# Graph attention scores on one Trainium2 core: queries kept in SBUF, nodes told apart by binary digits, one scan for the block maxima

**Profiler page.** How to read it: one execution, slowest core, us unless ns; L and a number is a source line. 1 busy time by engine, 2 the same in 40 slices (tenths; PEclk the granted TensorE clock), 3 DMA queues, 4 the chain that set the end, 5 groups by cost and what they waited for, 6 DMA issues and landing times. The chain is left out here.

```text
span 7072.4 us, 83051 instructions
## 1 busy us (share of the span) xinstructions
PE 4557.1 (64%) x21361; PEld 3100.9 (44%) x21362; DVE 3579.9 (51%) x7884; ACT 1588.9 (22%) x3893; POOL 4728.7 (67%) x4602
## 2 busy tenths in 40 slices
PE   3000688888766666668888855555557777876554
PEld 2000466666434444446657633333334444544433
DVE  9940355555448888888884433223224443343223
ACT  1000466666433333322225400000000000000000
POOL 3877777777647777764442167767767776776775
PEclk6555799999876666679999977777779888997676
DMA  2112222222156666654430055555556663444333
GB/s 71 36 47 54 63 71 72 72 72 73 32 167 204 204 203 205 204 175 121 120 89 14 24 159 162 163 152 161 162 146 196 203 193 123 144 151 116 102 101 95
DMA packets 470814, 870.43 MB, mean 123 GB/s; under 512 B 147824, under 2 KB 305739, under 8 KB 464094
## 3 DMA queue, kind: packets, MB, share of 16 engines
q0 software_dynamic: 231584, 622.89, 31.2%
q1 hardware_dynamic: 239038, 245.17, 10.7%
HBM read 707.70 MB, written 160.03 MB: 123 GB/s over the span
## 5 line engine op out<-in xcount | busy, mean ns | idle before, releaser
L1435 POOL DMA_INDIRECT p_rows<-table,idx_s x1320 | 1289.2, 977 | 574.5 <-issue 379.1
L1480 PE MATMUL p_psA<-p_rows,p_hot 128*128 128x256 bf16 (+1 forms) x4840 | 914.7, 354 | 744.5 <-DMA p_rows<-table,idx_s 565.5
L1480 PEld LDWEIGHTS p_psA<-p_rows,p_hot 128*128 128x128 bf16 (+1 forms) x4840 | 628.1, 135 | 1005.1 <-issue 861.2
L564 POOL DMA_INDIRECT rec_s<-p_rec_out,p_row_s x416 | 485.4, 1167 | 221.3 <-issue 126.5
L1690 POOL DMA_INDIRECT p_kg<-kv_table,p_at x440 | 447.9, 1018 | 211.0 <-issue 113.4
L653 PE MATMUL p_psW<-p_wf,p_upto 128*128 128x256 f32 x1760 | 482.6, 435 | 131.5 <-DVE p_upto L802 130.4
L583 POOL DMA_INDIRECT p_space<-h_table,p_space x440 | 477.6, 1085 | 134.1 <-issue 134.1
L1791 DVE TENSOR_REDUCE p_best<-p_psM 128x8 f32<-128x1024 f32 x440 | 536.1, 1218 | 45.7 <-PE p_psM L1710 45.4
L1435 POOL DMA_INDIRECT p_rows<-rel_table,edge_d x440 | 429.9, 977 | 180.3 <-issue 127.7
L1255 POOL DMA_INDIRECT p_rows<-rel_table,edge_d x440 | 434.3, 987 | 161.5 <-issue 132.3
L388 POOL DMA_INDIRECT rec_d<-edge_d,norm x416 | 405.7, 975 | 154.1 <-issue 126.2
(11 more groups left out here) (331 smaller groups left out, 8831.2 us busy)
## 6 DMA issues: line engine op xcount, KB each, us to landing
v_sorted<-p_kg SPq DMA_DIRECT2D x110, 512.0 KB, 3.8
p_val<-v_sorted SPq DMA_DIRECT2D x110, 512.0 KB
rel_table<-p_o SPq DMA_DIRECT2D x50, 1024.0 KB, 4.4
p_rows<-table,idx_s POOLq DMA_INDIRECT x1320
p_space<-rec_s SPq DMA_DIRECT2D x110, 136.0 KB, 2.1
p_rows<-rel_table,edge_d POOLq DMA_INDIRECT x880
p_rec_out<-edge_attr SPq DMA_DIRECT2D x103, 128.0 KB, 2.3
table<-p_o SPq DMA_DIRECT2D x50, 192.0 KB
```

Source lines behind the costliest of these rows:

```text
L564: pool.indirect_dma_start(g.rec_s_rows, bass.IndirectOffsetOnAxis(ap=row_s[:, n * U + u:n * U + u + 1], axis=0), rec_out[q][:, u, :], None ...
L1435: pool.indirect_dma_start(rows[q][:, u, :], None, table, bass.IndirectOffsetOnAxis(ap=idx(n * U + u), axis=0))\
L1480: step = pe.matmul(psA[:, bass.ds(at[u], D)], hot[q][:, u, :], rows[q][:, u, c * D:(c + 1) * D], start=False, stop=(c == terms - 1), skip_ ...
```

**Starting point.**

| | us |
|---|---|
| median of three runs | 7088.62 |
| profiled execution, device time | 7074.18 |
| its span | 7072.4 |
| PE busy in the span (64%) | 4557.1 |
| DVE busy (51%) | 3579.9 |
| POOL busy (67%) | 4728.7 |
| ACT busy (22%) | 1588.9 |

**Task.**

```python
Q = (h @ Wq).reshape(n, H, HD)          # n = 3125, H = 8, HD = 32
K = (h @ Wk).reshape(n, H, HD)
V = (h @ Wv).reshape(n, H, HD)
score = jnp.einsum('ehd,ehd->eh', K[src], Q[dst]) / np.sqrt(HD) + edge_bias
m = jax.ops.segment_max(score, dst, num_segments=n)
ex = jnp.exp(score - m[dst])
denom = jax.ops.segment_sum(ex, dst, num_segments=n)
attn = ex / denom[dst]
out = jax.ops.segment_sum(attn[:, :, None] * V[src], dst, num_segments=n)
return out.reshape(n, DIM) @ Wp + bp
```

**Modification.** The queries no longer go to HBM. `linear` gets `cut_into`: its last 256 columns are cut by DVE into three bf16 parts that stay in SBUF (`q_parts`). In `score_pass` a group has 4 indirect DMAs in place of 8. The queries of a group's edges are made by PE: `turn_hot` transposes the mask that tells which node an edge points to, ACT copies it (`copy_hot`), `expand` multiplies it by the block's three query parts (12 products of 256 columns), and ACT copies the result to SBUF (`copy_queries`). The product of K and Q moves from DVE to POOL, in place on that copy.

The mask `cold` is gone. Each edge's score parts are joined by 14 more columns, the 7 binary digits of its place in the block and their complements. The matrix `choose` has ones for the parts and -1e30 for each digit that a node does not have, so that one product of 38 rows gives the score where edge and node belong together and a very negative number elsewhere.

The maxima of each tile are kept (`best`) and are merged at the end by one scan over the tiles for each head, and 25 copies that read two registers each. The counts add up in PSUM for the whole pass. The loops are written out in full (`unrolled`), with constant waits. `Digits` takes the place of `Choosers`: POOL makes the digits and the type masks beside `linear`. `find_blocks` gets one more DVE operation, for the last tile of each block.

The diff, cut to its core:

```diff
-def score_pass(core, g, acc, q_table, kv_table, score, type_hot, choose):
+def score_pass(core, g, acc, q_parts, kv_table, score, type_hot, digits):
+    KR, QR, SR = 4, 2, 3
...
             def _(act):
+                def copy_hot(n):
+                    act.wait_ge(counted, n + 1)
...
+                    act.activation(hotT[n % 2][:, :, :], turned_hot, ACT.Copy).then_inc(shown, 1)
+                def copy_queries(n):
+                    act.wait_ge(expanded, n + 1)
+                    if n >= QR:
+                        act.wait_ge(reduced, n - QR + 1)
+                    act.activation(qs[n % QR][:, :, :], psQ[:, :, :], ACT.Copy).then_inc(q_in, 1)
...
-                pipelined(act, groups, ring, [(4, stage), (2, mask), (1, copy_split), (1, keep)])
+                unrolled(groups, [(4, copy_hot), (3, copy_queries), (1, copy_split), (5, mask), (2, enter_digits)])
...
             def _(pool):
+                def fetch(n):
+                    q = n % KR
+                    if n >= KR:
+                        pool.wait_ge(stored[q], n // KR * 16)
+                        pool.wait_ge(multiplied, n - KR + 1)
                     for u in range(U):
...
+                        pool.indirect_dma_start(kg[q][:, u, :], None, kv_table,
+                                                bass.IndirectOffsetOnAxis(ap=g.edge_d[:, j, D_SRC:D_SRC + 1], axis=0))\
+                            .then_inc(gathered[q], 16)
+                def multiply(n):
+                    q = n % KR
+                    pool.wait_ge(gathered[q], (n // KR + 1) * (16 * U))
+                    pool.wait_ge(q_in, n + 1)
+                    a = qs[n % QR][:, :, :]
+                    pool.tensor_tensor(a, kg[q][:, :, 0:D], a, ALU.mult).then_inc(multiplied, 1)
-                pipelined(pool, groups, ring, [(0, fetch)])
+                unrolled(groups, [(4, fetch), (2, multiply)])
...
             def _(pe):
+                def turn_hot(n):
+                    at = starts_of(core.nc, g, at_c, n, (NB - 1) * R)
+                    pe.wait_ge(hotted, n + 1)
...
+                    for u in range(U):
+                        pe.transpose(turned_hot[:, u, :], hot[n % 2][:, u, :], g.ident4[:, 0:P])
+                    for u in range(U):
+                        step = pe.matmul(psC[:, bass.ds(at[u], R)], hot[n % 2][:, u, :], type_hot[:, n * U + u, :],
+                                         start=False, stop=True, skip_group_check=True)
+                    step.then_inc(counted, 1)
+                def expand(n):
+                    at = starts_of(core.nc, g, at_q, n, (NB - 1) * PARTS * D)
+                    pe.wait_ge(shown, n + 1)
+                    if n:
+                        pe.wait_ge(q_in, n)
+                    for u in range(U):
+                        for c in range(PARTS):
+                            step = pe.matmul(psQ[:, u, :], hotT[n % 2][:, u, :], queries[:, c * D:][:, bass.ds(at[u], D)],
+                                             start=(c == 0), stop=(c == PARTS - 1))
+                    step.then_inc(expanded, 1)
...
-                    for h in range(0, H, 4):
-                        pe.matmul(psM[u % 2][:, h:h + 4, :].rearrange("p h e -> p (h e)"), cold[t.q][:, u, :],
-                                  g.ident4[:, :], start=True, stop=False)
                     for h in range(H):
-                        step = pe.matmul(psM[u % 2][:, h, :], choose[:, u * H + h, :], splitT[t.q][:, :],
-                                         start=False, stop=(h % 4 == 3))
+                        step = pe.matmul(psM[u % 2][:, h, :], choose[:, h, :], splitT[n % SR][:, u, :], start=True, stop=True)
...
-                pipelined(pe, groups, ring, [(0, show_half(0)), (1, turn_split), (0, show_half(1)), (0, count)])
+                unrolled(groups, [(4, turn_hot), (0, show_first), (3, expand), (1, turn_split), (0, show_last)])
...
             def _(dve):
-                def multiply(t):
...
-                def take(u, which):
...
-                def tally(u):
...
-                pipelined(dve, groups, ring, [
-                    (0, find(0)), (-1, load_old_firsts), (-1, take(U - 1, "old")), (-1, tally(0)), (2, finish),
...
+                unrolled(groups, [(2, reduce), (0, find(0)), (2, finish), (0, find(1)), (2, divide(0)), (2, divide(1)),
+                                  (2, divide(2)), (0, find(2)), (2, divide(3)), (2, divide(4)), (0, find(3))])
...
+                for h in range(H):
+                    link(dve.tensor_tensor_scan(best[:, h, :], starts[:, :], best[:, h, :], 0.0, ALU.add, ALU.max))
+                for k in range(NB):
+                    last = load_one(core.nc, DVE, plan.last, k, 0, NT - 1)
+                    b = block_of_rank(core.nc, g, plan, DVE, k)
+                    dve.tensor_copy(tops[:, bass.ds(b * H, H)], best[:, :, bass.ds(last, 1)].rearrange("p h o -> p (h o)"))\
+                        .then_inc(picked, 1)
```

In `linear`, per node block, and in the side task:

```diff
+                def part_queries(t):
+                    value, rest = psO[t.q % RO][-1][:, 0:D], part_rest[:, :]
...
+                    dve.tensor_copy(o[:, 0:D], value).then_inc(part_step, 1)
...
+                    dve.tensor_tensor(rest, value, o[:, 0:D], ALU.subtract).then_inc(taken[-1], 1)
...
+                    dve.tensor_copy(o[:, D:2 * D], rest).then_inc(part_step, 1)
...
+                    dve.tensor_tensor(rest, rest, o[:, D:2 * D], ALU.subtract).then_inc(part_step, 1)
...
+                    dve.tensor_copy(o[:, 2 * D:3 * D], rest).then_inc(part_step, 1)
...
+        for k in reversed(range(DIGITS)):
+            link(pool.tensor_scalar(digit, place, float(1 << k), float(1 << k), ALU.is_ge, ALU.mult))
+            link(pool.tensor_tensor(place, place, digit, ALU.subtract))
+            link(pool.tensor_scalar(self.digits[:, :, k], digit, 1.0 / (1 << k), None, ALU.mult))
+            link(pool.tensor_scalar(self.digits[:, :, DIGITS + k], digit, -1.0 / (1 << k), 1.0, ALU.mult, ALU.add))
+        for k in range(R):
+            link(pool.tensor_scalar(self.type_hot[:, :, k], edge_f[:, :, D_TYPE], float(k), None, ALU.is_equal))
```

More of the change, by code:

```diff
@@ L833, in linear @@
            norm=None, hidden=None, again=None,
-           before=ACT.Copy, side=None):
+           before=ACT.Copy, side=None, cut_into=None):
     NB, ring = g.NB, g.LRING
@@ L1592, in _, with unrolled, starts_of @@
                             take(k)
-def score_pass(core, g, acc, q_table, kv_table, score, type_hot, choose):
-    groups, ring = g.NT // U, g.RING
+def unrolled(groups, stages):
+    ahead, behind = max(lead for lead, _ in stages), min(lead for lead, _ in stages)
+    for k in range(-ahead, groups - behind):
+        for lead, step in stages:
+            if 0 <= k + lead < groups:
+                step(k + lead)
+def starts_of(nc, g, table, n, high):
+    return nc.values_load_multi_w_load_instructions(
+        table[0:1, bass.ds(n * U, U)], engines=[PE], min_val=0, max_val=high,
+        skip_runtime_bounds_check_because="the sort has made them from the number of blocks")[1]
@@ L1603, in score_pass @@
+def score_pass(core, g, acc, q_parts, kv_table, score, type_hot, digits):
+    groups, NB, NT, plan = g.NT // U, g.NB, g.NT, g.by_dst
     edge_f = g.edge_d[:, :, :].bitcast(F32)
-    UH = U * H
+    KR, QR, SR = 4, 2, 3
+    TERMS, WORDS = PARTS * H, PARTS * H + 2 * DIGITS
+    best = flat(acc)[:, 0:H * NT].rearrange("p (h t) -> p h t", h=H)
+    queries = q_parts[:, :, :].rearrange("p b f -> p (b f)")
     with core.phase() as s:
[L1606 to L1620, removed]
-        psM = [s.ps(f"psM{r}", [P, H, P]) for r in range(2)]
[L1622 to L1629, removed]
@@ new lines, in _ @@
+                for h in range(H):
+                    for k in range(PARTS):
+                        link(dve.memset(by_node[:, h, k * H + h:k * H + h + 1], 1.0))
+                node = digits[:, NT, :]
+                for at, other in ((0, DIGITS), (DIGITS, 0)):
+                    link(dve.tensor_scalar(by_node[:, :, TERMS + at:TERMS + at + DIGITS], bc(node[:, other:other + DIGITS], 1, H),
+                                           -BIG, None, ALU.mult))
+                link(dve.tensor_scalar(block_i[:, :], g.blk_d[:, :], 1.0 / ROW, 0.25, ALU.mult, ALU.add))
@@ L1811, in _, with step @@
[L1811 to L1817 removed]
+                    def step(n):
+                        dve.wait_ge(spread, n * U + u + 1)
+                        dve.tensor_reduce(best[:, :, n * U + u], psM[u % 2][:, :, :], X, ALU.max).then_inc(found, 1)
@@ new lines, in _ @@
+                dve.wait_ge(found, U * groups)
+                for h in range(H):
+                    link(dve.tensor_tensor_scan(best[:, h, :], starts[:, :], best[:, h, :], 0.0, ALU.add, ALU.max))
[4 more added lines that the diff above has]
+                        .then_inc(picked, 1)
```

278 lines of the change are left out of this document (149 added, 129 removed).

**Outcome.** Faster: a run takes 1.6% less time than it did.

The changed kernel takes 6974.8 us (median of 6971.0 to 6983.4), the kernel before 7087.4 us beside it: a ratio of 0.9844, 95% interval 0.9827 to 0.9861. The forecast was 6972. Its total came out; two of its terms did not, and their errors nearly cancel.

The account below looks back on a forecast made before the run. POOL's issue of indirect DMAs was taken as the bound, 10.29 us a group. After: 29 + 110 x 9.0 - 6 + 34 + 4 = 1051 us against 1167, so 7088.6 - 116 = 6972; range 6830 to 7045.

Parts of the forecast that it names:

- The product: Score pass, POOL: the K and Q product over 128x1024 f32 takes 2.3 us, 1.91 to 2.92.
- the 9.0 us: Score pass: predicted time of one group with the layout's holding, 8.3 to 9.6 us; chance 0.60.
- the one at the slow clock: Score pass group laid out with TensorE at 1.2 GHz: second divide pair held 0.95 us, group ends at 9.1.
- the hold: Score pass: DVE's two-SBUF-operand divide steps wait until POOL's product ends, 2.2 us lost in the fast-clock layout.
- rival 1: Score pass: no holding, or only part; PE, ACT and mask loop about 7.9 us a group, 6851 us; chance 0.25.
- `expand` is released late by ACT's mask: Score pass, PE: listed sign that the forecast is wrong; no size given.
- Rivals 2 and 3: Score pass: 2, slower product and clock, 7104 to 7148 us, chance 0.08; 3, POOL's issue still bounds, 7071 to 7104.
- +4 us (0 to 15): Projection ahead of the score pass: growth from POOL's small operations holding some DVE steps and two added last-block steps.
- Hidden, barely: Projection: DVE's five steps and transposed copy, 2.6 us a node block, fit beside PE's 2.8 us.
- The listed sign (over 15 us): Projection: growth by more than 15 us would show the forecast wrong.
- The tail: End of score pass: three passes, 8 scans, 25 copies and two copies, 34 us with nothing beside it.
- Head and missing end: Score pass: DVE's steady rhythm begins 29 us in; the missing first reduction of next groups saves 6 us.

Follow-up runs that it names:

- two kernels without one: Changed kernel with all five divisions ahead of the third search: 6944.7 us; changed kernel with the K and Q product back on VectorE: 6949.5 us.
- one part: Changed kernel with one of three bfloat16 query parts in the spreading products, 4 products a group instead of 12: 6961.8 us, ratio 0.9831.
- 128 rows: Changed kernel with divisions before the third search and mask before the query copy, plus split rows zero-padded from 38 to 128: 6948.9 us.

**Why the prediction was right, and where it was not.**

**The bound before and the product.** GpSimd's issue of gathers was the bound by the trace of before, and with half of them gone the pass took 149.6 us less; no run put the other four back by themselves. The product was taken at 2.3 us and took 2.345. The estimate from the Trainium skill's "GPSIMD Engine Reference" (section 3.1, Elementwise), 2.25, would have served as well.

**The group.** Of the layouts behind the 9.0 us, the one at the slow clock was nearly the trace. From the end of the last search (2601.24): `expand` ends at 3.76 (forecast 3.8), the product begins at 4.96 (5.2) and ends at 7.30 (7.5), the second pair of divisions arrives at 6.42 (6.55) and stays there for 0.93 (0.95). The group closes at 8.70, not 9.1. That the hold exists, that it strikes the subtraction and that it ends with GpSimd's product are shown: the earlier trace rows carried over to steps of 32 columns. A cast, with one SBUF operand, is held like a subtraction (2.24 us for 0.18), which the prediction did not expect. The rule of the Trainium skill's "Advanced Engine Details and Errata" (VectorE Performance Modes) was the right one to follow for the casts; its table gives a `tensor_tensor` no 2-port mode, so the held subtractions are not covered by it and were read from the earlier trace rows alone. The size was 0.28 us too high, 31 us in 110 groups. And that this ring sets the group was a near thing: the mask's ring, 8.54 us, is 0.16 shorter. The hold costs that much by itself, not the 1.1 us that lie between the forecast and rival 1.

**The rivals.** Rival 1 priced the pass without a hold at 7.9 us a group, and two kernels without one gave 8.53 and 8.54: its ring (turn_hot, score products, `expand`, copies, mask) is real, but at granted clocks of 0.61 to 0.62 it is longer: between its own two ends, 6.9 us at the full clock and 9.3 at half of it, 0.61 gives 8.4. The prediction listed "`expand` is released late by ACT's mask" as a sign of error, and TensorE's wait of 1.5 us a group for that mask, ahead of `expand`, is in the trace. Taken away alone it gives nothing, because the other ring is as long. Rivals 2 and 3 didn't come: the product took 2.35, and switching between product and gather costs GpSimd less than 0.2 us (2599.85 to the next gather at 2599.99).

What the layout missed is that the hold is no price to be added but a coupling. It was laid out once, for one set of durations. Shorter spreading (one part) or a faster clock (128 rows) move the product onto an earlier step, or onto a step more often, and the group stays at or goes back to 8.5 to 8.7. With one part VectorE is full, its own 6.5 us and the hold; why the others settle where they do was not derived.

**The projection.** This is the step that failed: "+4 us (0 to 15)", measured +35. "Hidden, barely" was right for VectorE's five steps: without GpSimd's operations the stretch grows by 3 us. That these operations hold some of the steps was said, but not sized. The cover of 2.75 us a block left no room for a hold, and the operations, counted as 38 small ones and never priced, are busy for 82 of 85 us. A row was at hand: 0.73 us for 256 columns on GpSimd gives 1.26 for 441, 38 of them 48 us, half of the projection, with a held step in each block of that half. The subtractions came out shorter (0.97), the operations with a scalar at 1.7 to 3.3 us longer still. The listed sign (over 15 us) was there.

**Head and tail.** The tail was put at 34 us and is 33.9 to the next pass's first load, with copies 0.84 apart (0.9). Head and missing end were put at 23; 983.9 us to the end of the loop less 110 x 8.72 leave 24.7.

**The sum.** -31 in the groups and +31 in the projection cancel. Head and tail add 2 us, the stages ahead (+8) and behind (+3) another 11, of which the forecast had nothing and whose cause is not shown: by the two traces it is 13 us off. The medians hide 10 of these, because the profiled execution lay 13.2 us below its median before and 3.7 after. That a forecast with two terms 31 us off came out within 3 us is luck. Two slips in the prediction have no effect: VectorE's 5.70 + 0.66 + 0.40 us come to 6.8, not 6.9, and its 8.1 us a group before are 8.4 by the earlier trace rows (163 of 200 us, at 10.29 a group).

**What to carry to other kernels.**

Where two engines exclude each other, ask of the order, not of the sum, whether their operations can meet: put the held steps where what releases them also keeps the holder away, here right behind the wait for GpSimd's product. If shortening a loop gains nothing, look for a step whose length has changed in answer; and where two rings are of one length, test both edits together, since each alone looks worthless. An operation that is "hidden" still needs a price, first of all on the engine that can hold the one hiding it.

**What was not expected of the hardware.**

- TensorE's granted clock did not follow its busy time. In 2200 to 2400 us it was 0.70 before the change with 134 us busy, 0.59 after with 165, and 0.50, its lower level of 1.2 GHz, with one query part and 144 us busy. Score products over 128 rows in place of 38, the same in number and columns, raised it from 0.67 (183 us busy) to 0.90 (147).
- A cast that began 0.5 us ahead of GpSimd's product, while the last gather ran, was held to the product's end too (2611.97 to 2614.87; the product from 2612.45). The earlier trace rows had shown the first comer going through. All 35 casts held with the 128 rows began so, 0.5 us ahead. The traces don't show what differs; in the earlier trace rows no gather was running.
- On GpSimd an operation with a scalar costs more a column than one with two tensors: 441 columns take 1.72 us in f32 and 2.1 to 3.3 with a spaced bf16 output (`Digits`), while a subtraction of two tensors over the same 441 takes 0.97 and the product over 1024 takes 2.35. VectorE takes 1.14 us for the same spaced write, 0.48 where the output is f32 and dense.
